# Setup of a two-layer block: first loads in another order with semaphores of their own, first layer norm ahead of masks, other columns and angles

## What was changed

SP's list is reordered. Both `c` come first, then batch 0's x, layer 0's `wmod`, `consts`, the position ids, the weights of the first pair, `once`, layer 1's `wmod`, and then the rest as before. The first ones count on semaphores of their own: `c_in`, `wmod_in`, `const_in` (constants and position ids), `once_in`, `wmod1_in`. `setup_loads` keeps the rest.

ACT's first exponential waits for `c_in`. DVE goes on with SiLU, the statistics of x, the two groups of columns that the first layer norm needs (`first_columns`), the rest of the norm; behind it come `masks`, `other_columns` and `angles`. The copy `router0_rep` goes behind the first ten items of row maxima, together with DVE's wait for `setup_loads`. PE makes two groups of columns once `wmod` is in, then the other ten (in another bank) once layer 1's `wmod` is in, then transposes. ACT computes the sine (`rope_tables`) ahead of `first_pair` step 3, followed by a repeated exponential whose result nobody reads.

The core of the diff:

```diff
+            for l in range(2):
+                load(c_raw[:, l, :], i[f"L{l}_c"].rearrange("b d -> d b"), "c_in")
             load_x(0)
-            load(consts[:, :], const_dram[:])
-            load(room[:, 0:7 * P], once_dram[:])
-            for l in range(2):
-                load(wmod[:, l, :], i[f"L{l}_wmod"])
-                load(c_raw[:, l, :], i[f"L{l}_c"].rearrange("b d -> d b"))
+            load(wmod[:, 0, :], i["L0_wmod"], "wmod_in")
+            load(consts[:, :], const_dram[:], "const_in")
+            load(pos_int[:, :], i["L0_ffn_position_ids"].rearrange("b (c p) -> p (b c)", p=P), "const_in")
             load_weights(0)
+            load(room[:, 0:7 * P], once_dram[:], "once_in")
+            load(wmod[:, 1, :], i["L1_wmod"], "wmod1_in")
...
@@ tensor
-            pe.wait_ge(sem("setup_pool"), 4)
-            pe.wait_ge(sem("setup_dve"), 1)
-            pe.wait_ge(sem("setup_masks"), 7)
-            for l in range(2):
-                for a in range(6):
-                    last = mm(bank[0][:, (6 * l + a) * B:(6 * l + a + 1) * B], wmod[:, l, a * D:(a + 1) * D], silu_c[:, l, :])
+            pe.wait_ge(sem("setup_silu"), 1)
+            pe.wait_ge(sem("wmod_in"), 16)
+            for a in range(2):
+                last = mm(bank[0][:, a * B:(a + 1) * B], wmod[:, 0, a * D:(a + 1) * D], silu_c[:, 0, :])
             last.then_inc(sem("setup_chain"), 1)
+            pe.wait_ge(sem("wmod1_in"), 16)
+            for n in range(2, 12):
+                l, a = divmod(n, 6)
+                last = mm(bank[1][:, (n - 2) * B:(n - 1) * B], wmod[:, l, a * D:(a + 1) * D], silu_c[:, l, :])
+            last.then_inc(sem("setup_chain"), 1)
+            pe.wait_ge(sem("const_in"), 32)
...
             for k in range(FIRST_STEPS):
+                if k == 3:
+                    pe.wait_ge(sem("other_cols"), 1)
+                    pe.wait_ge(sem("setup_masks"), 6)
+                    pe.wait_ge(sem("setup_pool"), 4)
                 first_pair(0, k)
             st_item(0, 0)
+            pe.wait_ge(sem("setup_loads"), N_SETUP_LOADS)
+            pe.wait_ge(sem("setup_masks"), 7)
@@ scalar
-            act.wait_ge(sem("setup_loads"), N_SETUP_LOADS)
+            act.wait_ge(sem("c_in"), 32)
...
+            def rope_tables():
+                act.wait_ge(sem("angles"), 1)
+                act.activation(trig[:, :, :, :, :].rearrange("p a b c f -> p (a b c f)"), angle[:, :, :, :].rearrange("p a n f -> p (a n f)"), ACT.Sin).then_inc(sem("setup_trig"), 1)
+                act.activation(c_den[:, :, :], c_raw[:, :, :], ACT.Exp, scale=-1.0)
...
             for k in range(FIRST_STEPS):
+                if k == 3:
+                    rope_tables()
                 first_pair(0, k)
+            act.wait_ge(sem("setup_loads"), N_SETUP_LOADS)
+            act.wait_ge(sem("other_cols"), 1)
@@ vector
-            dve.wait_ge(sem("setup_loads"), N_SETUP_LOADS)
...
-            straight(chain(-1))
+            first = chain(-1)
+            assert next(first) == "~lna_a"
+            first_columns()
+            straight(first)
+            masks()
+            other_columns()
+            angles()
             for k in range(FIRST_STEPS):
                 first_pair(0, k)
+            dve.wait_ge(sem("setup_trig"), 1)
+            dve.wait_ge(sem("setup_loads"), N_SETUP_LOADS)
+            dve.tensor_copy(router0_rep[:, :], router0[:, :].to_broadcast([P, P])).then_inc(sem("setup_masks"), 1)
```

More of the change, by code:

```diff
@@ L523, in adaln_kernel @@
         zeros_bf_dram = nc.dram_tensor("zero_rows_bf", [K_ALL - K_ST, 2, S], BF16).ap()
-        SEMS = """setup_loads setup_masks setup_pool setup_dve setup_c_exp setup_trig setup_chain setup_ones
+        SEMS = """setup_loads setup_masks setup_pool setup_c_exp setup_trig setup_chain setup_ones
+                 c_in wmod_in const_in once_in wmod1_in setup_silu first_cols other_cols angles
                  side_mm side_out dve_chain w_pair w_moe w_ffn w_rope mask_in stored
@@ L561, in load @@
                 sp.dma_start(dst, src, allow_slow_non_contiguous=True).then_inc(sem(s), 16)
-                SETUP_LOADS.append(1)
+                if s == "setup_loads":
+                    SETUP_LOADS.append(1)
             def load_x(b):
@@ L2018, in _ @@
             link(dve.reciprocal(c_den[:, :, :], c_den[:, :, :]))
[L2019 to L2038, removed]
-            link(dve.tensor_copy(extra[:, :, 1], const("row")))
-            dve.memset(extra[:, :, 0:1], 0.0).then_inc(sem("setup_dve"), 1)
-            dve.wait_ge(sem("setup_chain"), 1)
-            link(dve.tensor_copy(mod_col[:, :, :, :].rearrange("p l a b -> p (l a b)"), bank[0][:, 0:12 * B]))
-            dve.tensor_scalar(mod_col[:, :, 1::3, :], mod_col[:, :, 1::3, :], 1.0, None, ALU.add).then_inc(sem("setup_dve"), 1)
-            dve.wait_ge(sem("setup_trig"), 1)
+            tt(silu_c[:, :, :], c_raw[:, :, :], c_den[:, :, :], ALU.mult).then_inc(sem("setup_silu"), 1)
             def rsqrt(dst, src, bits, t_):
@@ L2662, in straight, with first_columns, masks @@
                     pass
-            straight(chain(-1))
+            def first_columns():
+                dve.wait_ge(sem("setup_chain"), 1)
+                link(dve.tensor_copy(mod_col[:, 0, 0:2, :].rearrange("p a b -> p (a b)"), bank[0][:, 0:2 * B]))
+                dve.tensor_scalar(mod_col[:, 0, 1, :], mod_col[:, 0, 1, :], 1.0, None, ALU.add).then_inc(sem("first_cols"), 1)
+            def masks():
+                dve.wait_ge(sem("const_in"), 32)
+                dve.tensor_copy(eye_bf[:, :], eye).then_inc(sem("setup_masks"), 1)
+                dve.memset(ones_bf[:, :], 1.0).then_inc(sem("setup_masks"), 1)
+                dve.wait_ge(sem("once_in"), 16)
+                dve.tensor_copy(before_bf[:, :], once[:, 6, :]).then_inc(sem("setup_masks"), 1)
+                for n, dst in enumerate((eye_halves, mask_q, mask_k)):
+                    dve.tensor_copy(dst[:, :, :], once[:, 2 * n:2 * n + 2, :]).then_inc(sem("setup_masks"), 1)
@@ new lines, in other_columns, with angles @@
+            def other_columns():
+                dve.wait_ge(sem("setup_chain"), 2)
+                link(dve.tensor_copy(mod_col[:, :, :, :].rearrange("p l a b -> p (l a b)")[:, 2 * B:], bank[1][:, 0:10 * B]))
+                link(dve.tensor_scalar(mod_col[:, 0, 4, :], mod_col[:, 0, 4, :], 1.0, None, ALU.add))
+                dve.tensor_scalar(mod_col[:, 1, 1::3, :], mod_col[:, 1, 1::3, :], 1.0, None, ALU.add).then_inc(sem("other_cols"), 1)
+            def angles():
+                link(dve.tensor_copy(pos_f[:, :], pos_int[:, :]))
+                link(tt(angle[:, 1, :, :], pos_f[:, :].unsqueeze(2).to_broadcast([P, B * MC, HD // 2]),
+                        const("invf").unsqueeze(1).to_broadcast([P, B * MC, HD // 2]), ALU.mult))
+                link(dve.tensor_copy(angle[:, 0, :, :], angle[:, 1, :, :]))
+                round_to = 12582912.0
+                for a in range(2):
+                    link(dve.tensor_scalar(turns[:, a, :, :], angle[:, a, :, :], 1.0 / (2.0 * np.pi), 0.25 * (1 - a), ALU.mult, ALU.add))
+                link(dve.tensor_scalar(turns[:, :, :, :], turns[:, :, :, :], round_to, None, ALU.add))
+                link(dve.tensor_scalar(turns[:, :, :, :], turns[:, :, :, :], -round_to, None, ALU.add))
+                two_pi = 2.0 * np.pi
+                part1 = 6.28125
+                part2 = float(np.float32(round((two_pi - part1) * 2 ** 21) / 2 ** 21))
+                part3 = two_pi - part1 - part2
+                tn, an = turns[:, :, :, :].rearrange("p a n f -> p (a n f)"), angle[:, :, :, :].rearrange("p a n f -> p (a n f)")
+                for part in (part1, part2, part3):
+                    link(dve.scalar_tensor_tensor(an, tn, -part, an, ALU.mult, ALU.add))
+                link(dve.tensor_scalar(angle[:, 0, :, :], angle[:, 0, :, :], float(np.pi / 2), None, ALU.add))
+                dve.tensor_scalar(an, an, 3.1415925, -3.1415925, ALU.min, ALU.max).then_inc(sem("angles"), 1)
+                link(dve.tensor_copy(extra[:, :, 1], const("row")))
+                link(dve.memset(extra[:, :, 0:1], 0.0))
```

10 lines of the change are left out of this document (1 added, 9 removed).

## The program it belongs to

```python
mod = (_silu(L0_c) @ L0_wmod).reshape(B, 6, 1, -1)
sa, ca, ga, sb, cb, gb = ...            # ga, gb: magnitudes raised to at least 0.25
h = _layernorm(x) * (1 + ca) + sa
x = x + ga * L0_attention(h)            # 16 heads of 64, causal softmax, output projection
h = _layernorm(x) * (1 + cb) + sb
x = x + gb * L0_ffn(h)                  # a router picks 63 tokens; RoPE attention and GELU MLP on them
# layer 1, the same frame: attention with 16 heads of 8 and a 3-axis RoPE,
# then 8 experts, of which each token takes its best two
```

## The kernel as it stood

| | |
|---|---|
| median of three runs | 2602.93 us |
| the profiled execution | 2604.56 us |
| its span (first to last instruction) | 2602.7 us |
| PE busy | 2131.1 us (82%) |
| DVE busy | 1572.8 us (60%) |
| ACT busy | 1266.9 us (49%) |
| POOL busy | 863.9 us (33%) |
| mean granted TensorE clock | 0.940 |

### One profiled run, no edit

How to read it: one execution, slowest core, us unless ns; L and a number is a source line. 1 busy time by engine, 2 the same in 40 slices (tenths; PEclk the granted TensorE clock), 3 DMA queues, 4 the chain that set the end, 5 groups by cost and what they waited for, 6 DMA issues and landing times.

```text
span 2602.7 us, 39857 instructions
## 1 busy us (share of the span) xinstructions
PE 2131.1 (82%) x14713; PEld 870.9 (33%) x14714; DVE 1572.8 (60%) x2815; ACT 1266.9 (49%) x2266; POOL 863.9 (33%) x932
## 2 busy tenths in 40 slices
PE   3989999899777788999868778899987687776766
PEld 2434444444312133444322113344431232122112
DVE  3444446456577836556576755655566677687673
ACT  1434333343357863343337864344335555666865
POOL 0656674464410025464421203455452100000202
PEclk9999999999989999999979989899997898898989
DMA  3001010010110000000120001000021100110000
GB/s 83 15 13 24 24 48 13 12 40 13 60 42 18 1 22 22 13 24 29 56 55 19 5 11 31 13 24 29 12 66 42 49 1 17 60 39 3 5 3 9
DMA packets 81200, 69.14 MB, mean 27 GB/s; under 512 B 46672, under 2 KB 62800, under 8 KB 80496
## 3 DMA queue, kind: packets, MB, share of 16 engines
q1 hardware_dynamic: 81008, 66.60, 9.2%
HBM read 57.58 MB, written 8.98 MB: 26 GB/s over the span
## 4 chain that ended last, share of the span: by engine, by line
PE 61%; DVE 22%; ACT 8%; issue 6%; SPq 3%; POOL 1%; DMA 1%; ACTq 0%; POOLq 0%; DVEq 0%
PE banks L954 59%; DVE pmax L2563 5%; ACT ring L1922 3%; DVE part_max L2112 3%; SPq L720 1%; ACT p_sum L1922 1%; PE banks L1093 1%; DVE room L2308 1%; DVE h L2082 1%; DVE tmp L2006 1%; ACT room L1691 1%; DVE stats L2070 1%; DVE room L2006 1%; DVE oT L2133 1%; PE banks L1483 1%
## 5 line engine op out<-in xcount | busy, mean ns | idle before, releaser
L2563 DVE TENSOR_REDUCE pmax<-banks 128x2 f32<-128x1024 f32 x512 | 610.5, 1222 | 193.5 <-PE banks L954 190.0
L954 PE MATMUL banks<-ring,v 128*9 128x512 f32 (+4 forms) x2816 | 558.5, 577 | 0.0
L2112 DVE TENSOR_REDUCE part_max<-banks 128x2 f32<-128x1024 f32 (+3 forms) x384 | 365.5, 958 | 308.2 <-PE banks L954 305.5
L954 PE MATMUL banks<-qT,kT 64*128 64x512 f32 (+4 forms) x2048 | 461.7, 514 | 73.8 <-DVE pmax L2563 31.0
L874 POOL TENSOR_TENSOR p_sum<-p_sum,ring 128x512 f32<-128x512 f32 (+3 forms) x320 | 305.7, 955 | 638.8 <-PE banks L954 414.4
L1922 ACT ACTIVATE ring<-banks 128x512 f32<-128x512 f32 x768 | 416.4, 597 | 128.2 <-PE banks L954 125.1
L1650 ACT ACTIVATE ring<-banks 128x1024 f32<-128x1024 f32 (+3 forms) x320 | 245.5, 767 | 444.2 <-PE banks L954 443.1
L876 POOL TENSOR_TENSOR p_sum<-p_sum,ring 128x512 f32<-128x512 f32 (+3 forms) x320 | 307.8, 962 | 25.1
L954 PE MATMUL banks<-oT 64*128 64x512 bf16 x1024 | 188.9, 400 | 96.5 <-ACT ring L1922 39.1
L923 POOL TENSOR_TENSOR room<-room 128x512 f32<-128x512 f32 x28 | 35.5, 1269 | 628.2 <-ACT room L1691 550.3
L954 PEld LDWEIGHTS banks<-qT,kT 64*128 64x128 f32 (+1 forms) x2048 | 144.7, 166 | 295.4 <-issue 100.5
(11 more groups left out here) (289 smaller groups left out, 2574.8 us busy)
## 6 DMA issues: line engine op xcount, KB each, us to landing
inv_bc<-softmax_inverses SPq DMA_DIRECT2D x64, 256.0 KB, 3.9
w_qk<-in_L_attn_w_qkv SPq DMA_DIRECT2D x64, 64.0 KB, 2.0
low<-in_L_ffn_attention_mask SPq DMA_DIRECT2D x4, 1024.0 KB, 5.8
stage<-rope_constants SPq DMA_DIRECT2D x4, 1024.0 KB, 5.5
x_b<-in_L_attn_x SPq DMA_DIRECT2D x4, 512.0 KB, 4.4
w_v<-in_L_attn_w_qkv SPq DMA_DIRECT2D x32, 64.0 KB, 2.1
stage<-in_L_ffn_w SPq DMA_DIRECT2D x8, 256.0 KB, 6.1
out<-x_b SPq DMA_DIRECT2D x16, 128.0 KB, 1.8
```

The source lines that it names most:

```text
L954: return pe.matmul(dst, lhsT, rhs, start=start, stop=stop)
L2112: dve.reduce_max(part_max[:, :, t, c], banks[MAX_PAIR[m]][:, :, 0:w], AX).then_inc(sem("row_max"), 1)
L2563: dve.reduce_max(pmax1[:, :, g, t, c], banks[(0, 3)[USE1["max", m, b] % 2]][:, :, :], AX).then_inc(sem("row_max1"), 1)
```

## Timing with the edit

Run time went down by 0.77%.

| | before | changed |
|---|---|---|
| median (4 runs each, side by side) | 2603.84 us | 2583.62 us |
| lowest to highest | 2602.41 to 2606.76 | 2581.10 to 2587.87 |
| ratio, 95% interval | | 0.9923 [0.9905, 0.9940] |
| profiled execution | 2604.56 us | 2582.76 us |
| its span | 2602.7 us | 2581.0 us |

The changed kernel is faster, by 20.2 us between medians and 21.7 us between spans. The forecast was 2581 us, and the measured median lies within its range of 2577.5 to 2586.5.

What follows compares the result with a forecast made beforehand. The start was taken as one serial line to PE's first transpose; moving it from 39.39 to 17.4 gains 22.0 us, 2604.56 - 22.0 = 2582.6, less 1.63 for the median 2580.9, forecast 2581 us, eight in ten between 2577.5 and 2586.5.

Steps and rivals of the forecast that it cites:

- What bounds the start: Before the first transpose at 39.39: one line of loads, DVE setup, PE columns, then layer norm, with nothing beside it.
- Layer 1's `wmod`: SP's load: issued at 6.9, landing at 13.0; ten column groups take 4.4 us, first transpose at 17.4, gaining 22.0.
- Rival 1: Layer 1's `wmod` lands at 16 to 22.5 behind single values and small pieces; gain 19 to 12.5 us; chance 0.13.
- The layer norm: DVE's norm ahead of the transposes: four tiles of h by 13.1, so the first transpose does not wait for it.
- What was moved behind: DVE's masks and angles, ACT's sine: cost nothing, with 4.5 us of cover before `kT` and 2.4 before `m_row`.
- What is late next: POOL's first `q_bf` cast waits for stores landing at 26.8 (26.0 to 29.0); first row maximum at 28.8, stores just hidden.
- Rival 2: The stores of ones and zeros gate POOL fully: gain 20 us, 2583 us; chance 0.10.
- rival 3: TensorE's clock at the first projection: earlier rise takes off up to 1.6 us, 2580.5; later 2583; within the forecast's 0.70.
- Given back or slower: Attention loses 22 us to TensorE's clock, 2603 and more, chance 0.02; or a later fixed transfer, 2603, chance 0.02.
- The sum: Whole kernel: 2604.56 - 22.0 = 2582.6 us against the profiled execution, 2580.9 against the median; forecast 2581.

Runs made afterwards that it cites:

- order_only: Kernel before with only the new order of loads, every engine still waiting for nearly all of them; median 2605.66 us, ratio to before 1.0010.
- split_only: Changed kernel with the loads in their old order, semaphores still split, engines' lists kept new; median 2582.96 us, ratio to before 0.9917.
- ids_back: Changed kernel with the position ids loaded behind `wmod_rows` again, on a semaphore of their own; ratio to before 0.9919.
- stores_early: Changed kernel with the four stores of ones and zeros issued right behind layer 1's `wmod`; ratio to before 0.9917.
- angles_first: Changed kernel with DVE's angles back ahead of the statistics of x; ratio to before 0.9935.
- columns_stores_ids: Changed kernel with ten column groups among the row maxima, stores behind layer 1's `wmod`, position ids behind `wmod_rows`; ratio to before 0.9915.
- wmod1_second: Changed kernel with layer 1's `wmod` directly behind layer 0's, stores behind `once`, position ids behind `wmod_rows`; median 2578.77 us, ratio to before 0.9907.
- stores_ids: Changed kernel with the four stores behind layer 1's `wmod` and the position ids behind `wmod_rows`; ratio to before 0.9910.
- columns_behind: Changed kernel with the ten other column groups among PE's row maxima and their DVE copy behind the tenth maximum; ratio to before 0.9927.

## Afterwards

### Why the prediction was right, step by step

**What bounds the start.** Right. The start was one line behind a single wait, with all of DVE's and PE's setup ahead of the norm; order_only leaves this as it is and gains none, split_only takes the wait apart and has the new lists, and gains 20.8 us. By its chain rather more than half is the wait's.

**Layer 1's `wmod`.** The step's end was right by two errors that nearly cancelled. It was issued at 9.72, not 6.9, and it landed 4.0 us after that, not 6.1 (13.0 less 6.9). What is in the way shows in this kernel's stretches (columns as above):

```profile
6.00:7.00 1.00, 0.00 (x0) 0.00 (x0) 0.50 (x3) 0.00 (x0) 0.00 (x0) 1.00 1.03 403
...
8.00:9.00 1.00, 0.59 (x3) 0.50 (x3) 0.93 (x10) 0.00 (x0) 0.00 (x0) 1.00 0.38 27
9.00:10.00 1.00, 0.00 (x0) 0.00 (x0) 0.83 (x7) 0.00 (x0) 0.00 (x0) 1.00 0.54 122
```

I had priced the position ids by the 1 us of the DMA engines' time in which 37 GB/s were moved. Their larger price is on SP: the next issue takes 4.25 us (the first of the two `w_qk`, from 3.89 to 8.14), and meanwhile the engines run out of work, at a share of 0.38 and 27 GB/s between 8 and 9 us. SP's timeline of the kernel before had the sign of it, and I didn't read it there: the issue right behind the position ids is four times as long as its neighbours.

```profile
8.99 0.43 SPq L561 DMA_DIRECT2D pos_int<-in_L_ffn_position_ids  x1
9.47 2.13 SPq L561 DMA_DIRECT2D w_out<-in_L_attn_w_out  x1
```

In ids_back the stretch from 8 to 9 us moved 334 GB/s:

```profile
8.00:9.00 1.00, 0.36 (x2) 0.27 (x2) 0.93 (x11) 0.00 (x0) 0.00 (x0) 1.00 1.02 334
```

In the changed kernel the DMA engines were half idle when `wmod` came (0.54 from 9 to 10 us), and it landed fast, as this row of its DMA issues shows (count, KB each, median us to landing; the window holds only layer 1's):

```profile
room<-in_L_wmod SPq DMA_DIRECT2D x1, 384.0 KB, 4.0
```

The ten groups began at 13.79 instead of 13.0, took 4.43 us (4.4 predicted), and the transposes came at 18.08 instead of 17.4: a gain of 21.3 instead of 22.0. Rival 1, a much later `wmod`, was wrong in its result (16 to 22.5), though its mechanism, single values ahead of `wmod`, was at work.

**The layer norm.** Right, with more slack than needed: ACT's exponential at 3.52 (5 predicted), statistics at 6.50 (6.4), the first groups of columns at 7.60 (about 8), h from 11.56 to 13.70 (half of it at 13.1 predicted, all of it at 14.2).

**What was moved behind.** Right. `kT` waited 4.55 us for PE (4.5 predicted). The sine's block ran from 30.11 to 33.24, 3.13 us (3.1 predicted), and PE released `m_row` 2.36 us later (2.4). The activations stand 0.02 us behind the ends of the two table loads. The 5.8 us, an estimate from the 2.66 us per switch in the Trainium skill's "ScalarE: Activation LUTs", section "What ACT_TABLE_LOAD costs", were not seen here either.

**What is late next.** The mechanism was right and the size off. I took 26.8 for the landing of the stores between bounds of 26.0 and 29.0; POOL was released at 27.90. The chain of the changed kernel goes through them:

```profile
23.98 3.86 DMA zero_rows_bf<-q_bf
27.90 1.17 POOL q_bf L855 x2
```

The last store was issued 0.8 us later than before (23.98, 23.19 in the earlier trace rows), which I had ruled out, and took 3.86 us, not 3.6. The first maximum came at 29.77, not 28.8. Rival 2 thus holds in part: the stores do gate POOL, and stores_early shows that this cost 0.2 us, as the other path was just as late.

**The clock.** Full clock is first granted at 25.4, 3.3 us behind the start of the projection at 22.10, and before it was 3.6 us behind (46.98 and 43.36). So rival 3's earlier rise came, by 0.3 us of time, and was worth 0.17 us (the eight records took 5.41, 5.58 before), far inside the 1.6 that I allowed; in angles_first the clock rose 5.6 us behind the projection's start, and that cost 1.05. The 4.4 to 5.3 us of column records without a pause don't raise the clock in any kernel here: one record takes 0.35 us from the first to the last of them, in columns_stores_ids at full clock 0.25, and in the changed kernel the first projection records, 4 us behind them, still run at half rate. The Trainium skill's "TensorE: Matmul & The Clock Gate", section "What's actually happening", would have them raise it. What I gave as the sign against that, the half rate 10 us on in the kernel before, can't tell: PE had stood idle for 6.3 us between.

**Given back or slower.** Neither. The shift is 21.3 at the first transposes and from the first exponential to 390 us, and the mean granted clock is 0.941.

**The sum.** 22.0 predicted; 21.3 at the start and 21.7 between the spans. The 20.2 between the medians differs from these by less than the spread of single runs, whose four values reach from 2581.10 to 2587.87. Of the 2.6 us between the forecast and the median, 0.9 are the kernel before's own: its median over four runs is 2603.84, and the forecast started from 2602.93. That the start came within 0.7 us is in part luck, by the two errors on `wmod` above.

### What to carry to other kernels

Split a setup wait that counts every load by what each engine needs first, and put ahead in each engine's list what the first heavy stretch waits for: by the chain the first was worth some 12 us here and the second some 10, while the change's new order of the loads added nothing (wmod1_second, with layer 1's `wmod` and the stores moved up and the ids back, brought 5 us more). After moving a start, look at once for what used to be long done, above all stores out of a buffer that is about to be overwritten: two limits that stand side by side must be moved together, and each alone seems worth nothing. A small load of single values can be cheap in bytes and yet hold up the next issue on its queue by 2 to 4 us, so it goes behind whatever is urgent; and work put into a gap of one engine is only free if the engine that sets the pace doesn't come to wait for it.

### What the runs showed of the hardware

- The issue behind the 8 KB load of position ids (2048 single values) is long on SP wherever it stands, and longer where it stands early: 3.80 to 4.42 us with the ids issued at 3.4 (4.25 in the changed kernel, 3.80 in stores_early, 4.42 in order_only), 4.16 in ids_back (7.38), 2.71 in stores_ids (8.68), 3.02 in wmod1_second (8.88), 2.13 before (8.99) and in split_only (9.28). The issues next to it mostly take 0.43 to 0.6. The same `w_out` issue that takes 4.16 behind the ids in ids_back takes 0.43 in the changed kernel, away from them. Why it shrinks with the place was not tried.
- The granted clock can stay at half through busy stretches: in columns_behind from 26.8 to 50.7, with PE busy for 17.61 of 23.90 us.
